# An adaLN block with gated linear attention and a mixture of experts: early split of expert 0's weights, eight padding stores from two queues, and expert outputs in halves

## The edit

Five things are done. The padding rows are stored 256 at a time, one store for each expert, four from SP's queue and four from ACT's. Expert 0's W1 is split in attention step NC (ACT copies the high part, DVE subtracts), the high part of its W2 is copied by ACT in the same step, and the low part is subtracted on DVE behind the tables; the first tile's flag becomes 0, so that no split is done there. ACT loads its gelu table ahead of the padding stores. The second matmul of a tile raises its semaphore for each half of 128 rows, its halves go to two PSUM banks that all tiles share, and DVE adds the bias and scales half by half. The two scatter-additions of a tile no longer wait for one another but for both of the tile before; the padding rows of the two halves therefore point to different rows behind the output.

```diff
-            load(out[T:T + P, :], pad_rows[:, 0:D], pads_stored)
+            load(out[T:T + W, :].rearrange("(h p) c -> p h c", p=P), pad_rows[:, :, 0:D], pads_stored)
...
+        def store_pads(eng, e):
+            first = eng.value_load(tab_p[0:1, e:e + 1], min_val=e * REGION, max_val=e * REGION + T)
+            eng.dma_start(scratch[bass.ds(first, W), :].rearrange("(h p) c -> p h c", p=P),
+                          pad_rows[:]).then_inc(pads_stored, 16)
+        def half_of_w1(k):
+            half = slice(k * FF // 2, (k + 1) * FF // 2)
+            return w1[:, 0:KD * FF].rearrange("p (j n) -> p j n", j=KD)[:, :, half], w1_hi_r[:, :, half], w1_lo_r[:, :, half]
...
 # SP, behind the attention
-            for e in range(E):
-                first = sp.value_load(tab_p[0:1, e:e + 1], min_val=e * REGION, max_val=e * REGION + T)
-                for h in range(HALVES):
-                    load(scratch[bass.ds(first + h * P, P), :], pad_rows[:], pads_stored)
+            for e in range(0, E, 2):
+                store_pads(sp, e)
...
 # POOL, tile_step
                     for h in range(HALVES):
-                        done = [(m_tok, i + 1), (m_out, i + 1)]
-                        if h == 1:
-                            done.append((added[0], 16 * (i + 1)))
-                        elif isinstance(i, int) and i == 0:
+                        done = [(m_tok, i + 1), (m_out, 2 * i + h + 1)]
+                        if h == 0 and isinstance(i, int) and i == 0:
...
-                        else:
-                            done.append((added[1], i * 16))
+                        elif h == 0:
+                            done += [(added[k], i * 16) for k in range(HALVES)]
...
 # ACT, step, ahead of "if finish: owT"
+                if isinstance(s, int) and s == NC:
+                    act_e.wait_ge(experts_loaded, 16 * 2 * RING)
+                    act_e.wait_ge(u_ready, NC)
+                    act_e.wait_ge(proj_ready, NC)
+                    for k in range(2):
+                        raw, hi, lo = half_of_w1(k)
+                        A.copy(hi, raw).then_inc(w1_hi_made, 1)
...
 # ACT, step, behind "if route: gap_exp"
+                if isinstance(s, int) and s == NC:
+                    A.copy(w2_hi_r[:, 0:KF * D], w2[:, 0:KF * D]).then_inc(w2_hi_made, 1)
...
 # ACT, behind the attention
+            A.preload_act_table_set("gelu_apprx_tanh_and_others")
+            act_e.wait_ge(pad_places_ready, 1)
+            for e in range(1, E, 2):
+                store_pads(act_e, e)
             act_e.wait_ge(tables_ready, 1)
-            act_e.wait_ge(pads_stored, 16 * (HALVES * E + 1))
+            act_e.wait_ge(pads_stored, 16 * (E + 1))
...
 # DVE, step, behind o_ln
+                if isinstance(s, int) and s == NC:
+                    for k in range(2):
+                        raw, hi, lo = half_of_w1(k)
+                        dve.wait_ge(w1_hi_made, k + 1)
+                        V.tensor_tensor(lo, raw, hi.bitcast(F32), ALU.subtract).then_inc(w1_split, 1)
...
 # DVE, behind the attention
-            setup.then(V.tensor_scalar(tile_f[:, 0:1], tile_e[:, 0:1], 1.0, None, ALU.add))
+            setup.then(V.tensor_copy(tile_f[:, 0:1], tile_e[:, 0:1]))
...
+            dve.wait_ge(w2_hi_made, 1)
+            V.tensor_tensor(w2_lo_r[:, 0:KF * D], w2[:, 0:KF * D], w2_hi_r[:, 0:KF * D].bitcast(F32),
+                            ALU.subtract).then_inc(w2_lo_made, 1)
...
 # DVE, tile_step
-                    dve.wait_ge(m_y, i + 1)
-                    after(dve, m_out, i)
-                    V.tensor_tensor(y_b, p_a[:, u, :].rearrange("p (h d) -> p h d", h=HALVES),
-                                    b2_all[:, bass.ds(e * D, D)].unsqueeze(1).to_broadcast([P, HALVES, D]),
-                                    ALU.add).then_inc(m_y_biased, 1)
-                    dve.wait_ge(m_y_biased, i + 1)
+                    after(dve, m_out, 2 * i)
                     for h in range(HALVES):
-                        last = V.scalar_tensor_tensor(out=y_out[u][:, h, :], in0=y_b[:, h, :], scalar=xs[slot][:, h, bass.ds(e + D, 1)],
-                                                      in1=gb[:], op0=ALU.mult, op1=ALU.mult)
-                    last.then_inc(m_out, 1)
+                        dve.wait_ge(m_y, 2 * i + h + 1)
+                        V.tensor_tensor(y_b[:, h, :], p_a[:, h, 0:D], b2_all[:, bass.ds(e * D, D)],
+                                        ALU.add).then_inc(m_y_biased, 1)
+                        dve.wait_ge(m_y_biased, 2 * i + h + 1)
+                        V.scalar_tensor_tensor(out=y_out[u][:, h, :], in0=y_b[:, h, :], scalar=xs[slot][:, h, bass.ds(e + D, 1)],
+                                               in1=gb[:], op0=ALU.mult, op1=ALU.mult).then_inc(m_out, 1)
...
 # PE, tile_step
-                    after(pe, m_out, i - 1)
+                    after(pe, m_out, 2 * i)
...
-                        dst = p_a[:, u, h * D:(h + 1) * D]
+                        dst = p_a[:, h, 0:D]
...
-                    last.then_inc(m_y, 1)
+                        last.then_inc(m_y, 1)
```

More of the change, by code:

```diff
@@ L140, in build @@
         region0 = sb("region0", [P, E])
-        ids = sb("ids", [P, NC + 1])
+        ids = sb("ids", [P, NC + HALVES])
         cnd = sb("cnd", [P, KD])
@@ L148, in build @@
         gb = sb("gb", [P, D])
-        pad_rows = sb("pad_rows", [P, ROW])
+        pad_rows = sb("pad_rows", [P, HALVES, ROW])
         class Lodger:
@@ L567, in _ @@
             numbers(base[:], [[REGION, E]], 0)
-            numbers(ids[:], [[P, NC + 1]], 1)
+            numbers(ids[:], [[P, NC + HALVES]], 1)
             numbers(it_rows[:], [[W, NW]], 0)
@@ L571, in _ @@
             order.then(nc.gpsimd.memset(pad_rows[:], 0.0))
-            order.then(nc.gpsimd.tensor_copy(pad_rows[:, ID:ID + 1], ids[:, NC:NC + 1]))
+            order.then(nc.gpsimd.tensor_copy(pad_rows[:, :, ID], ids[:, NC:NC + HALVES]))
             nc.gpsimd.memset(one_e[:], 1.0)
@@ L636, in tile_step @@
                     for h in range(HALVES):
-                        done = [(m_tok, i + 1), (m_out, i + 1)]
-                        if h == 1:
-                            done.append((added[0], 16 * (i + 1)))
-                        elif isinstance(i, int) and i == 0:
+                        done = [(m_tok, i + 1), (m_out, 2 * i + h + 1)]
+                        if h == 0 and isinstance(i, int) and i == 0:
                             for k in range(2):
                                 pool.wait_ge(x1_stored[k], 16 * NC // 2)
-                            pool.wait_ge(pads_stored, 16 * (HALVES * E + 1))
-                        else:
-                            done.append((added[1], i * 16))
+                            pool.wait_ge(pads_stored, 16 * (E + 1))
+                        elif h == 0:
+                            done += [(added[k], i * 16) for k in range(HALVES)]
                         wait_apart(pool, *done)
@@ L794, in tile_step @@
                 if "rows" in parts:
-                    act_e.wait_ge(m_out, i)
+                    act_e.wait_ge(m_out, 2 * i)
                     rows_of(i + 3, (slot + 3) % 4)
@@ L1344 @@
     _, T, D = inputs["L0_attn_x"].shape
-    args.append(nc.dram_tensor("out_0_dram", (T + P, D), _mybir.dt.float32, kind="ExternalOutput").ap())
+    args.append(nc.dram_tensor("out_0_dram", (T + 2 * P, D), _mybir.dt.float32, kind="ExternalOutput").ap())
     build(nc, *args)
```

## What the kernel has to compute

```python
x = L0_attn_x
h = _layernorm(x) * (1 + ca) + sa
x = x + ga * _L0_attn_ref(h, ...)          # gated linear attention: a scan over the tokens
h = _layernorm(x) * (1 + cb) + sb
# _L0_ffn_ref(h):
scores = xf @ Wr + br
_, top_idx = jax.lax.top_k(scores, K)
mask = jax.nn.one_hot(top_idx, E).sum(-2) > 0
router_weights = jax.nn.softmax(jnp.where(mask, scores, -jnp.inf), axis=-1)
h = jax.nn.gelu(jnp.einsum('td,edp->etp', xf, W1) + b1[:, None, :])
y = jnp.einsum('etp,epd->etd', h, W2) + b2[:, None, :]
out = jnp.einsum('te,etd->td', router_weights, y)
x = x + gb * out
```

## Baseline

| | before |
|---|---|
| median of 3 executions | 968.58 us (968.27 to 972.14) |
| profiled execution, its own time | 966.65 us |
| its span in the trace | 964.6 us |
| PE busy | 834.3 us (86%) |
| DVE busy | 660.1 us (68%) |
| ACT busy | 440.1 us (46%) |
| POOL busy | 382.5 us (40%) |
| scatter-additions (`out_dram<-host_n,tok`), issue to landing | 72, 4.7 us median |
| row loads (`ln_host<-expert_rows`), issue to landing | 36, 3.0 us median |

### One profiled run, no edit

One profiled execution on the slowest core, in us unless ns is written; L12 is line 12 of the kernel. 1 busy time (PEld: TensorE's weight loads), 2 busy tenths in 40 slices (PEclk: granted clock), 3 DMA queues, 4 the chain that ended last, 5 costly groups with the idle time before them and its releaser, 6 DMA issues.

```text
span 964.6 us, 23092 instructions
## 1 busy us (share of the span) xinstructions
PE 834.3 (86%) x6879; PEld 731.7 (76%) x6880; DVE 660.1 (68%) x1527; ACT 440.1 (46%) x1164; POOL 382.5 (40%) x404
## 2 busy tenths in 40 slices
PE   4798889988888889888239989998998998999992
PEld 4576666666666666666139989898998998999992
DVE  2468888888888888887536757667476574765751
ACT  1476666666666666664124333233333333333330
POOL 5124444444444344443212343434433443354442
PEclk9999999999999999998559999999999999999997
DMA  6401111111111111111223242424225233222222
GB/s 233 157 18 57 51 50 56 40 55 56 44 56 46 49 56 50 50 50 41 89 91 106 47 119 55 122 45 126 45 45 131 45 100 76 45 46 46 46 24 31
DMA packets 53191, 65.01 MB, mean 67 GB/s; under 512 B 5955, under 2 KB 48661, under 8 KB 53013
## 3 DMA queue, kind: packets, MB, share of 16 engines
q1 hardware_dynamic: 29908, 36.00, 11.4%
q0 software_dynamic: 13440, 18.36, 10.5%
q10 hardware_dynamic: 9792, 10.03, 3.9%
HBM read 39.47 MB, written 24.90 MB: 67 GB/s over the span
## 4 chain that ended last, share of the span: by engine, by line
PE 45%; DVE 27%; issue 14%; DMA 9%; DVEq 2%; SPq 1%; ACT 1%; ACTq 0%; POOL 0%; POOLq 0%
PE p_a L1117 20%; PE p_cum L1117 8%; PE p_gz L1117 5%; DVE w_hi L895 5%; PE p_qk L1117 4%; DMA ln_host<-expert_rows 4%; DMA out_dram<-host_n,tok 4%; PE p_v L1117 4%; DVE w_parts L918 2%; PE p_a L1287 1%; DVE st L827 1%; DVE x L946 1%; PE p_qk L1136 1%; DVE host_o L907 1%; DVE st_x L827 1%
## 5 line engine op out<-in xcount | busy, mean ns | idle before, releaser
L648 POOL DMA_INDIRECT out_dram<-host_n,tok x72 | 150.6, 2092 | 267.7 <-DMA out_dram<-host_n,tok 195.6
L1117 PE MATMUL p_a<-w_hi_r,acts_r 128*128 x1152 | 207.7, 279 | 0.1
L1117 PEld LDWEIGHTS p_a<-w_hi_r,acts_r 128*128 128x128 f32 x1152 | 178.1, 188 | 0.3 <-issue 0.3
L1117 PE MATMUL p_a<-w_lo_r,acts_r 128*128 x576 | 160.8, 279 | 0.0
L789 ACT ACTIVATE x_host<-p_a,mods 128x256 f32<-128x256 f32 x72 | 36.8, 561 | 191.2 <-PE p_a L1287 189.6
L1117 PEld LDWEIGHTS p_a<-w_lo_r,acts_r 128*128 128x128 f32 x576 | 108.2, 188 | 0.0
L1079 DVE CAST acts_r<-acts 128x2048 fp32r<-128x2048 f32 x36 | 44.2, 1227 | 81.2 <-ACT acts L780 81.2
L600 POOL TENSOR_TENSOR ln_host<-w_parts,gam 128x256 f32<-128x256 f32 x32 | 23.1, 722 | 188.5 <-DVE w_parts L936 188.5
L625 POOL DMA_INDIRECT expert_rows<-rows,pos x64 | 64.1, 1002 | 49.4 <-issue 32.4
L1081 DVE TENSOR_TENSOR acts_r<-acts,acts_r 128x2048 fp32r<-128x2048 f32 x36 | 82.5, 2293 | 1.2
L895 DVE TENSOR_TENSOR w_hi<-p_a,upto 128x1024 f32<-128x1024 f32 x64 | 75.3, 1218 | 3.1 <-PE p_a L1117 2.9
(11 more groups left out here) (210 smaller groups left out, 1828.7 us busy)
## 6 DMA issues: line engine op xcount, KB each, us to landing
w<-in_L_ffn_W_dram SPq DMA_DIRECT2D x16, 1024.0 KB, 8.2
ln_host<-expert_rows ACTq DMA_DIRECT2D x36, 272.0 KB, 3.0
host_x<-in_L_attn_x_dram SPq DMA_DIRECT2D x64, 128.0 KB, 2.1
out_dram<-x SPq DMA_DIRECT2D x32, 128.0 KB, 1.7
expert_rows<-pad_rows SPq DMA_DIRECT2D x16, 136.0 KB, 1.7
acts<-in_L_wmod_dram SPq DMA_DIRECT2D x1, 1536.0 KB, 6.5
out_dram<-host_n,tok POOLq DMA_INDIRECT x72, 4.7
b_all<-in_L_ffn_b_dram SPq DMA_DIRECT2D x1, 1024.0 KB, 7.8
```

What stands on the lines that cost most here:

```text
L648: nc.gpsimd.indirect_dma_start(out=out, out_offset=bass.IndirectOffsetOnAxis(ap=tok[u][:, h:h + 1], axis=0), in_=y_out[u][:, h, :], in_off ...
L1117: return nc.tensor.matmul(dst, lhsT, rhs, start=start, stop=stop, skip_group_check=True)
```

## On the chip

The edit saved 3.5% of the run time.

The changed kernel takes 936.06 us (median, 935.72 to 936.64), the kernel before 969.21 us (968.27 to 972.14): a ratio of 0.9648 with a 95% interval of 0.9632 to 0.9665, or 33 us.

A forecast was written before the change was run, and what follows sets the result against it. Bounds: the way from attention to experts, the expert changes, and the scatters behind the last matmul. Gains of 5 + 9.5 + 7 = 21.5 us gave 947 us, range 935 to 959.

The forecast's parts named there:

- on the way from attention to experts: Attention to tile 1's start: 11 us gained by stores and early split, less 4 and 2 us given back; net 5 us.
- at the expert changes: Expert changes: outputs in halves and an earlier POOL subtraction cut TensorE's 11.8 us of row waits; gain 7 us.
- at the end: Behind the last output: with two scatters at a time the last pair lands near 955 us; gain 9.5 us.
- half of it and a little clock, 7 us: Expert changes: half of TensorE's 11.8 us of waits for rows, plus a little clock, counted as 7 us.
- away from DVE's scaling: Expert changes: POOL, free of waits between scatters, subtracts W2's low part earlier, apart from DVE's scaling; no size of its own.
- a row load beside weights: First rows: loading beside expert 2's 2 MB, as seen at 7.54 us against 2.75, costs say 4 us.
- The outputs in halves: Expert changes: outputs made in halves come about 0.8 us sooner.
- 5.02 us subtraction: Start: taken as the end of expert 0's split, at 508.9 us, behind which tile 1 starts.
- The padding rows landed: Start: eight padding stores from two queues land at about 482 us, 6.5 us earlier.
- The first row load: Start: expert 2's 2 MB, asked for just as the first rows load, lengthens that load by say 4 us.
- The drain of the attention: End of attention: copies and subtractions placed in the drain delay its chain by about 2 us.
- The strongest way to the other side: POOL blocks DVE's activation split, 2 us at seven changes; drain and first rows lose 5 each: 971 us; chance of slower 0.03.

## Afterwards

### Why the prediction was right, and one term of it too small

The prediction said 947 us, in a range of 935 to 959, by three gains: 5 us on the way from attention to experts, 7 us at the expert changes, 9.5 us at the end. Measured were 936.06 us, 1.1 us above the lower end of the range, so it was right by little. Direction and places were right; the term for the expert changes was half of what it should have been. By the traces the terms missed by 6.6 us at the changes and 2.5 us at the start, both too low, and by 0.4 us too high at the end.

**The main cause of the 33 us is that a tile's two scatter-additions no longer wait for one another.** With only this taken back the kernel took 964.9 us, 28.8 us more. (That is more than the 22.7 us which the tiles and the end gained together: with scatters in a row again, the outputs in halves, whose PSUM banks all tiles share, made TensorE wait 8.5 us for outputs, where the kernel before had no such waits.) It acts in two places. At the end, the time from the last matmul to the span's end fell from 18.6 to 9.5 us, as forecast. Among the tiles, POOL, which makes the low part of the next expert's W2 by a subtraction, comes to it about 5 us sooner, measured against the tile's matmuls, because it isn't held by a landing between two scatters; with the scatters in a row again the subtraction was back at its old place.

**The step that was too small is the term for the expert changes.** There TensorE waited 11.8 us for rows, and the prediction counted "half of it and a little clock, 7 us". The tiles gained 13.6 us. The waits for rows went entirely (11.8 us to none), and so did what followed them. Here is TensorE before, behind a wait of 2.48 us, and one tile later (stretch, its length, busy time, granted clock, share and rate of the DMA):

```profile
570.20:584.20 14.00, 13.58 (x101) 0.88 0.25 42
584.20:595.90 11.70, 11.70 (x102) 1.00 0.29 48
```

A tile at a granted clock of 0.88, so part of it at 1.2 and the rest at 2.4 GHz, took 14.0 us instead of 11.7; of the five waits, three were followed by such a tile, and two by one of about 12.4 us. That is some 8 us behind the waits, where the prediction had a little clock. In the changed kernel 6.3 us of new short waits are set against the 11.8 and the 8, 5.3 of them for outputs.

**The mechanism was named, but one link was missing.** The prediction had POOL's subtraction move "away from DVE's scaling". With that subtraction alone held back to its old place, and the scatters still side by side, the kernel took 957.4 us, 21.4 us more, so its place accounts for the whole gain among the tiles. But DVE's delay isn't what TensorE pays for. The end of the subtraction releases the load of a later expert's 2 MB; where it ends late, that load starts 1.0 us before the row load and stretches it to 8.35 us, while in the changed kernel, with the row load asked for at the same moment, the 2 MB are 6.7 us ahead. With the subtraction held back and the 2 MB cut to 16 KB each, DVE's scaling still took 4.28 us, the row loads at most 3.8 us, TensorE waited for no row, and the time was 928.3 us. The kernel before had shown this by itself: at its last two expert changes DVE's two scalings took 4.7 us (0.88 us elsewhere), as at the others, but no 2 MB were left to load, the row loads took 2.9 and 2.8 us, and TensorE didn't wait. So the wait needs the transfer just ahead of the row load, and the late subtraction is what puts it there. The prediction knew that a row load beside weights takes 7.54 us and used it for the start, but not here.

**The outputs in halves** were given 0.8 us a change. With whole outputs the tiles took 423.0 us against 423.3: nothing among the tiles in sum, since 4.0 us of waits for rows came back and the 5.3 us for outputs went. At the end whole outputs cost 3.4 us in the trace (12.9 us against 9.5). The run as a whole spread from 937 to 945 us, so what halves are worth in all isn't settled.

**The start** was right in most of its parts. One line was misread: the 5.02 us subtraction that the prediction took for the end of expert 0's split is DVE's split of tile 1's rows, which took 0.69 us for tile 0. It was held by POOL's subtraction of expert 0's W2 (4.59 us from 503.75 us), which the early split takes away from there as well. The padding rows landed at 482.3 us (forecast 482). The first row load lost 3.8 us beside expert 2's weights (forecast 4): with that load held until the rows were there, it took 2.82 us instead of 6.55, and the kernel 933.0 us. The drain of the attention lost 0.85 us (forecast 2; from the last chunk's statistics to the table of places it is 13.70 us against 12.85). With the old start put back the kernel took 7.8 us more, against the 5 us forecast; its three parts (stores, early split, early gelu table) weren't measured apart, and the figure also holds the spread of the attention's end, which lay between 471.7 and 474.5 us in the traces of these kernels.

**The strongest way to the other side**, POOL's earlier subtraction blocking DVE's split of the activations at 2 us of TensorE's time a change, did happen: at one change the split of x took 6.23 us instead of 0.69, at the next the first half of the activations' split 5.94 instead of 1.23. The Trainium skill's page "SBUF — State Buffer", section "Who interferes with whom", says that the port pair which VectorE and GpSimd share is an exclusive lock, and that a VectorE instruction with two SBUF inputs contends with a GpSimd instruction that reads SBUF. The trace agrees: the operation of 6.23 us, which has two such inputs, ends 0.6 us after POOL's of 5.16 us, though it had started 0.5 us ahead of it. It cost TensorE some 0.6 us at most changes, not 2. These waits go with the early subtraction: held back late, it left one wait for an output, 1.6 us at the last tile.

### What to carry to other kernels

When a wait ends with a slow load, look at which other transfer started just ahead of it and which instruction released that one. Here moving the release was worth some 20 us, while the instruction that seemed late could stay as long as it was. Two engines that block one another needn't be parted; it is enough that the blocked one is hit where it runs ahead of the bottleneck. And a gain read from waits should include the lower clock behind each wait, with the tile behind it set beside a tile further on.

### What the runs showed of the hardware

- A row load of 272 KB from ACT's queue took 2.6 to 3.8 us in the run whose later 2 MB were cut to 16 KB. Asked for 1.0 to 4.0 us behind 2 MB from SP's queue, it took 6.2 to 9.2 us in the traces of these kernels; at expert changes, 5.8 to 6.7 us behind, 2.9 to 3.5 us. The Trainium skill's page "DMA: Bandwidth & Descriptors", section "Issuing engines are not separate DMA queues", says that transfers from several engines interleave on the same 16 DMA engines; the runs agree.
- Waits of TensorE of like length were followed by different clocks: behind 2.08 to 2.48 us, three times, twelve matmuls took 2.25 to 2.58 us, but behind 2.38 and 2.61 us they took 1.67 and 1.69 us (kernel before).
- DVE can be held on the smallest of operations. With whole outputs, a cast of two columns took 4.57 us beside POOL's subtraction (timeline of DVE, 545 to 570 us):

```profile
546.03 4.57 DVE L1123 CAST tok<-ln_host 128x2 uint32<-128x2 f32 x1
```
